# A four-layer MoE kernel: the work between layers taken part by part in four parts

## What was changed

Sum, sigmoid, `r`, transposes, copy and logits go in four parts of two tiles. A PSUM bank holds both halves of the channels of one part, and `xT` is laid out by part, so each part has one copy. The logits of a part stand behind the transposes of the next. VectorE alternates sums and products: sum 0, r 0, sum 1, r 1, sum 2, sum 3, r 2, r 3. In layer 0 only banks, layout and the number of logit groups change.

```diff
-        xT = route[:, NT * D:2 * NT * D].rearrange("p (c n) -> p c n", c=C)
+        xT = route[:, NT * D:2 * NT * D].rearrange("p (h c n) -> p h c n", h=PARTS, c=C)
-        xT_ps = [ps[0], ps[1], ps[4], ps[5]]
+        xT_ps = [ps[1], ps[4], ps[2], ps[3]]
...
+        def xT_tile(c, j):
+            tiles = NT // PARTS
+            return xT[:, j // tiles, c, j % tiles * P:(j % tiles + 1) * P]
...
                 def transpose_x(h):
                     pe.wait_ge(*((s_r, h + 1) if l == 0 else (s_xin, PARTS * l + h + 1)))
-                    first, tiles = h * NT // PARTS, NT // PARTS
+                    tiles = NT // PARTS
                     for c in range(C):
-                        for j in range(first, first + tiles):
-                            at = j % (NT // 2)
-                            mm = pe.transpose(xT_ps[j // (NT // 2) * 2 + c][:, at * P:(at + 1) * P], r_sb[:, j, c * P:(c + 1) * P], ident[:, :])
-                        if (first + tiles) % (NT // 2) == 0:
-                            mm.then_inc(s_xtr, 1)
-                def logits(half):
-                    pe.wait_ge(s_xTa, 4 * l + 2 * half + 2)
-                    for j in range(half * NT // 2, (half + 1) * NT // 2):
+                        for j in range(tiles):
+                            at = (c * tiles + j) * P
+                            mm = pe.transpose(xT_ps[h][:, at:at + P], r_sb[:, h * tiles + j, c * P:(c + 1) * P], ident[:, :])
+                    mm.then_inc(s_xtr, 1)
+                def logits(h):
+                    pe.wait_ge(s_xTa, PARTS * l + h + 1)
+                    for j in range(h * NT // PARTS, (h + 1) * NT // PARTS):
...
                     pe.wait_ge(s_gst, PAIRS_PER_LAYER * (l + 1))
-                    for h in range(PARTS):
-                        transpose_x(h)
                     if l == 1:
                         pe.wait_ge(s_const_dve, 2)
-                    logits(0)
-                    logits(1).then_inc(s_lg, 1)
+                    transpose_x(0)
+                    for h in range(1, PARTS):
+                        transpose_x(h)
+                        logits(h - 1)
+                    logits(PARTS - 1).then_inc(s_lg, 1)
...
-            def copy_xT(l, q):
-                sc.wait_ge(s_xtr, 4 * l + q + 1)
-                sc.activation(xT[:, q % 2, (q // 2) * 512:(q // 2) * 512 + 512], xT_ps[q][:, :], ACT.Copy).then_inc(s_xTa, 1)
+            def copy_xT(l, h):
+                sc.wait_ge(s_xtr, PARTS * l + h + 1)
+                sc.activation(xT[:, h, :, :], xT_ps[h][:, :].rearrange("p (c n) -> p c n", c=C), ACT.Copy).then_inc(s_xTa, 1)
...
                 if l:
-                    sigmoids(l)
-                    for q in range(4):
-                        copy_xT(l, q)
+                    sigmoid(l, 0)
+                    for h in range(1, PARTS):
+                        sigmoid(l, h)
+                        copy_xT(l, h - 1)
+                    copy_xT(l, PARTS - 1)
...
                 if l > 0:
-                    add_up(ve, l)
                     ve.wait_ge(s_gst, PAIRS_PER_LAYER * (l + 1))
-                    for h in range(PARTS):
-                        make_r(l, h)
+                    add_up(ve, l, 0)
+                    make_r(l, 0)
+                    add_up(ve, l, 1)
+                    make_r(l, 1)
+                    add_up(ve, l, 2)
+                    add_up(ve, l, 3)
+                    make_r(l, 2)
+                    make_r(l, 3)
```

More of the change, by code:

```diff
@@ L303, in token_part, with add_up @@
             return m[:, h * NT // PARTS:(h + 1) * NT // PARTS, :]
-        def add_up(ve, l):
-            for h in range(PARTS):
-                ve.wait_ge(s_accin[h], 32 * l)
-                ve.tensor_tensor(token_part(x_sb, h), token_part(x_sb, h), token_part(acc1, h), ALU.add).then_inc(s_xr, 1)
+        def xT_tile(c, j):
+            tiles = NT // PARTS
+            return xT[:, j // tiles, c, j % tiles * P:(j % tiles + 1) * P]
+        def add_up(ve, l, h):
+            ve.wait_ge(s_accin[h], 32 * l)
+            ve.tensor_tensor(token_part(x_sb, h), token_part(x_sb, h), token_part(acc1, h), ALU.add).then_inc(s_xr, 1)
         @block.sync
@@ L536, in transpose_x @@
                     pe.wait_ge(*((s_r, h + 1) if l == 0 else (s_xin, PARTS * l + h + 1)))
-                    first, tiles = h * NT // PARTS, NT // PARTS
+                    tiles = NT // PARTS
                     for c in range(C):
-                        for j in range(first, first + tiles):
-                            at = j % (NT // 2)
-                            mm = pe.transpose(xT_ps[j // (NT // 2) * 2 + c][:, at * P:(at + 1) * P], r_sb[:, j, c * P:(c + 1) * P], ident[:, :])
-                        if (first + tiles) % (NT // 2) == 0:
-                            mm.then_inc(s_xtr, 1)
-                def logits(half):
-                    pe.wait_ge(s_xTa, 4 * l + 2 * half + 2)
-                    for j in range(half * NT // 2, (half + 1) * NT // 2):
+                        for j in range(tiles):
[5 more added lines that the diff above has]
+                    for j in range(h * NT // PARTS, (h + 1) * NT // PARTS):
                         for c in range(C):
-                            mm = pe.matmul(lg_ps[:, j * E:(j + 1) * E], xT[:, c, j * P:(j + 1) * P], gw[l][:, c, :], start=(c == 0), stop=(c == C - 1))
+                            mm = pe.matmul(lg_ps[:, j * E:(j + 1) * E], xT_tile(c, j), gw[l][:, c, :], start=(c == 0), stop=(c == C - 1))
                     return mm
@@ L566, in shared_up @@
                         for c in range(C):
-                            mm = pe.matmul(to[:, 0:w], xT[:, c, j * P:(j + 1) * P], W[l][:, E, w1_at(c) + o:w1_at(c) + o + w],
+                            mm = pe.matmul(to[:, 0:w], xT_tile(c, j), W[l][:, E, w1_at(c) + o:w1_at(c) + o + w],
                                            start=(c == 0), stop=(c == C - 1))
@@ L596, in _ @@
                     logits(0)
+                    logits(1)
                     transpose_pair(Pair(0, 2))
@@ L600, in _ @@
                     transpose_x(3)
-                    logits(1).then_inc(s_lg, 1)
+                    logits(2)
+                    logits(3).then_inc(s_lg, 1)
                 else:
@@ L743, in stage, with sigmoid @@
                 sc.activation(to, bank[:, :].rearrange("p (j q) -> p j q", j=4), ACT.Copy).then_inc(s_gst, 1)
[L745 to L748, removed]
+            def sigmoid(l, h):
+                sc.wait_ge(*((s_x, 16) if l == 0 else (s_xr, PARTS * (l - 1) + h + 1)))
+                sc.activation(token_part(sg, h), token_part(x_sb, h), ACT.Sigmoid).then_inc(s_sg, 1)
             def squares(l, tiles):
@@ L772, in _ @@
             weigh(Pair(0, 1), 1)
-            sigmoids(0)
+            for h in range(PARTS):
+                sigmoid(0, h)
             stage(Pair(0, 0))
@@ L1202, in _ @@
                             pair_phase(Pair(l + 1, p), k)
-            add_up(ve, LAYERS)
+            for h in range(PARTS):
+                add_up(ve, LAYERS, h)
 def kernel(**inputs):
```

## What the kernel has to compute

```python
x = x + L1_ffn(L1_cond(x, k, v, w, u, time_emb))       # layers 0, 2, 3 alike

def cond(r, k, v, ...):
    ...                                 # num, den, tf do not depend on x
    base = sigmoid(r) * (num / maximum(den, 1e-08))
    return base * (0.8 + 0.2 * tf)

def ffn(x, gate_w, ...):                # here for layer 3
    router_logits = x @ gate_w          # 1024x256 @ 256xE, E = 16, 8, 16, 8
    topk_w, topk_i = top_k(softmax(router_logits), K)
    ...                                 # experts, weighted sum, shared expert in layers 2 and 3
```

## The kernel as it stood

| | |
|---|---|
| median of 3 runs | 821.43 us (817.14 to 826.77) |
| the profiled execution | 818.14 us, its span 816.4 us |
| PE busy | 593.6 us (73%) |
| DVE busy | 413.7 us (51%) |
| ACT busy | 320.1 us (39%) |
| POOL busy | 358.0 us (44%) |
| mean granted TensorE clock | 0.922 |

### Its profile

One profiled execution on the slowest core, in us unless ns is written; L12 is line 12 of the kernel. 1 busy time (PEld: TensorE's weight loads), 2 busy tenths in 40 slices (PEclk: granted clock), 3 DMA queues, 4 the chain that ended last, 5 costly groups with the idle time before them and its releaser, 6 DMA issues.

```text
span 816.4 us, 10317 instructions
## 1 busy us (share of the span) xinstructions
PE 593.6 (73%) x2440; PEld 371.1 (45%) x2452; DVE 413.7 (51%) x851; ACT 320.1 (39%) x758; POOL 358.0 (44%) x282
## 2 busy tenths in 40 slices
PE   0033169999999551787764968889739999999991
PEld 0032135566666351344444535555434656565660
DVE  6997846767677125566643726557126112121221
ACT  4322044655544240565542446665423222222210
POOL 3201047787777403276660325887702302444332
PEclk9999999999999855899995899989958999999996
DMA  7980334665655561587746155766595201232317
GB/s 242 435 247 0 107 107 104 123 126 105 124 105 114 88 202 42 102 221 193 194 54 207 46 157 123 177 152 173 77 340 189 73 26 28 40 53 40 46 21 179
DMA packets 68373, 105.78 MB, mean 130 GB/s; under 512 B 12496, under 2 KB 57136, under 8 KB 67680
## 3 DMA queue, kind: packets, MB, share of 16 engines
q1 hardware_dynamic: 44512, 71.78, 26.5%
q0 software_dynamic: 23808, 33.35, 24.3%
HBM read 73.42 MB, written 31.68 MB: 129 GB/s over the span
## 4 chain that ended last, share of the span: by engine, by line
PE 33%; DMA 8%; DVE 6%; issue 6%; POOL 5%; ACT 4%; SPq 1%; ACTq 0%; POOLq 0%; DVEq 0%
PE ps L669 13%; PE ps L692 6%; PE ps L567 5%; PE ps L584 3%; POOL acc_dram L492 3%; DMA acc_dram<-yb,idx_map 2%; DMA route<-acc_dram 2%; POOL xg L483 2%; DMA xg<-xin_dram,idx_map 2%; DMA route<-in_fsideT 2%; PE ps L650 2%; DVE route L925 2%; PE ps L680 1%; SPq L369 1%; ACT L858 1%
## 5 line engine op out<-in xcount | busy, mean ns | idle before, releaser
L492 POOL DMA_INDIRECT acc_dram<-yb,idx_map x124 | 203.5, 1641 | 214.1 <-ACT yb L886 184.6
L669 PE MATMUL ps<-arena,tT 128*128 x588 | 265.9, 582 | 0.8 <-issue 0.2
L483 POOL DMA_INDIRECT xg<-xin_dram,idx_map x124 | 129.6, 1045 | 74.4 <-DVE idx_map L1142 37.9
L692 PE MATMUL ps<-arena,aT 128*128 (+1 forms) x588 | 155.0, 388 | 0.0
L669 PEld LDWEIGHTS ps<-arena,tT 128*128 128x128 f32 x588 | 108.0, 196 | 79.4 <-issue 70.0
L692 PEld LDWEIGHTS ps<-arena,aT 128*128 128x128 f32 (+1 forms) x588 | 100.2, 191 | 19.7 <-issue 11.4
L925 DVE TENSOR_TENSOR act<-s,ps 128x176 f32<-128x176 f32 (+2 forms) x85 | 39.9, 469 | 127.1 <-ACT s L858 93.0
L858 ACT ACTIVATE s<-ps 128x256 f32<-128x256 f32 (+2 forms) x124 | 50.2, 405 | 134.7 <-PE ps L669 134.6
L886 ACT ACTIVATE yb<-ps,xg 128x256 f32<-128x256 f32 x124 | 58.8, 474 | 92.5 <-PE ps L692 86.9
L650 PE MATMUL ps<-ident,xg 128*128 128x128 f32 x248 | 51.3, 290 | 47.7 <-ACT tT L848 25.9
L650 PEld LDWEIGHTS ps<-ident,xg 128*128 128x128 f32 x248 | 30.9, 145 | 75.9 <-issue 56.6
(11 more groups left out here) (164 smaller groups left out, 693.4 us busy)
## 6 DMA issues: line engine op xcount, KB each, us to landing
arena<-in_w SPq DMA_DIRECT2D x18, 768.0 KB, 5.3
arena<-in_w SPq DMA_DIRECT2D x4, 3072.0 KB, 20.1
arena<-in_w SPq DMA_DIRECT2D x17, 480.0 KB, 5.5
arena<-in_w SPq DMA_DIRECT2D x1, 6144.0 KB, 20.3
xin_dram<-route SPq DMA_DIRECT2D x4, 1024.0 KB, 4.6
acc_dram<-x_sb SPq DMA_DIRECT2D x4, 1024.0 KB, 7.4
x_sb<-acc_dram SPq DMA_DIRECT2D x16, 256.0 KB, 4.6
route<-acc_dram SPq DMA_DIRECT2D x16, 256.0 KB, 5.3
```

Of the source, the lines that this page charges most:

```text
L483: pool.indirect_dma_start(out=xg[:, q, 0:ly.row], out_offset=None, in_=xin_dram[l], in_offset=bass.IndirectOffsetOnAxis(ap=idx_map[:, r:r ...
L492: pool.indirect_dma_start(out=acc_dram[l][q], out_offset=bass.IndirectOffsetOnAxis(ap=idx_map[:, r:r + 1].bitcast(U32), axis=0), in_=yb[:, ...
L669: mm = pe.matmul(to[:, 0:w], tT[:, g % 2, c, :], W[l][:, bass.ds(e, 1), w1_at(c) + o:w1_at(c) + o + w].rearrange("p o n -> p (o n)"), star ...
L692: mm = pe.matmul(y_ps[g % 2][:, 0:D], aT[0:w, g % 2, j, :], W[l][0:w, bass.ds(e, 1), w2_at(j):w2_at(j) + D].rearrange("p o n -> p (o n)"), ...
```

## Timing with the edit

Faster: a run takes 0.6% less time than it did.

The changed kernel takes 815.77 us (median of 20 runs, 810.47 to 822.79), the kernel before 821.38 us (20 runs, 814.37 to 830.18). The ratio is 0.994, its 95% interval 0.9915 to 0.9965: 2.9 to 7.0 us faster, 4.9 in the middle. Each ratio in this document is of the fast executions alone, those within 1.5% of the fastest of the same kernel, while the medians are of all. The profiled execution took 815.25 us.

The account below looks back on a forecast made before the run. Nothing was taken as bound by throughput where the change acts, only a chain of waits at three layer boundaries. Savings of 3.4 + 1.9 + 2.0 = 7.3 us gave 814.1 us, range 809 to 820.

Parts of the forecast that it names:

- Boundary 1, a saving of 3.4 us: First layer boundary: with eight transposes and 24 logits left behind the last sum, the logits end near 302.0, saving about 3.4 us.
- Everything behind the logits shifts whole: Behind the logits at each boundary: all later work moves earlier by the full saving, because the routing waits for the logits.
- Boundaries 2 and 3, 1.9 and 2.0 us: Second and third layer boundaries: logits end at 445.7 instead of 447.6, saving 1.9 us; the third, same shape, given 2.0.
- if its clock still rises near 443.9: Boundary 2, TensorE: condition that the granted clock still rises near 443.9 us though work now comes in pieces; saving 1.9 us.
- The last sixteen logits: Boundary 2, TensorE: the final logit matmuls, behind the last transposes, were to take 1.9 us with the clock risen.
- The strongest case against it: Boundaries 2 and 3: broken-up start delays the clock's rise, logits cost 0.21 us each; about 822 us; no separate chance given.

## Afterwards

### Why the prediction was right in its range, and where two steps of it missed

The prediction gave 814.1 us (809 to 820) and a saving of 7.3; measured are 815.77 us and a saving of 5.6 between medians, 4.9 by the ratio (2.9 to 7.0).

- The main cause of the gain: half of the products and transposes now run before the last of four loads has arrived, and a quarter of the logits while it is being summed. In the old order (four sums, four products, 16 transposes, 32 logits) all of them waited. Each of the six boundaries traced in the new order, in three kernels without matmuls that fill waits, took 8.17 to 8.65 us from the last sum to the logits. The old order, in four such kernels, took 8.63 to 8.89 us where TensorE's clock rose from 0.50 during the burst (four of nine boundaries), and 11.75 where it did not (five of nine). So a boundary gains about 3.5 us or almost nothing, as the clock falls out in the old order. Averaged over these traces the logits come 3.6, 1.3 and 1.2 us nearer at boundaries 1, 2 and 3, an estimate of 6.1 us from few traces, beside the measured 2.9 to 7.0.
- Boundary 1, a saving of 3.4 us: right. The old order had run at 0.50 there, and the length went from 11.75 to 8.17 us, 3.58 less.
- "Everything behind the logits shifts whole" is the second step that missed, at boundary 1. In the two profiled executions the shift was whole up to the first matmuls on gathered rows (26.37 us behind the fourth sum, against 29.91), but the first expert block was done only 1.71 us nearer to it. The clock stood at 0.50 for about 7 us behind those matmuls (until near 326), and before for about 4 us (until near 327), which is most likely where the rest was given back. With the new order at boundary 1 alone the first block came 3.3 us nearer, so what is given back differs between executions.
- Boundaries 2 and 3, 1.9 and 2.0 us: the step that failed is "if its clock still rises near 443.9", the rise behind the transposes that the trace of before shows. In the changed kernel it did not come before the logits were done. The last sixteen logits were priced at 1.9 us and took 3.43, and the length to the logits was 8.36 and 8.40 us, only 0.30 and 0.23 less than in the profiled execution before.
- That the first expert block in these two executions still came 1.37 and 1.84 us nearer, close to the forecast, is in good part luck. At boundary 3 about 1.6 of the 1.84 us are the shared expert's first eight matmuls, 4.98 us against 6.59, because the clock came back earlier there. The order of work is not shown to be the reason: in a kernel with the old order at boundary 3 they took 5.24 us, and with the new order at boundaries 2 and 3 alone the first blocks came only 0.94 and 0.48 us nearer.
- The strongest case against it had the broken-up start hold the clock down and eat both savings and 3 to 5 us more. Its first half happened. Its price was wrong: at 0.50, two groups of transposes and 24 logits behind the last sum still end about when all of the old work does with the clock risen (8.36 to 8.65 us against 8.63 to 8.89). And a broken start is not what it takes. With the interleaving on TensorE alone, started in one piece as late as before, the clock stayed at 0.50 at all three boundaries and the kernel became slower, 826.08 us against 820.77. Interleaving without the early start costs; with it, it pays.
- Banks, layout and the single copy of each part were given no price, and none shows: alone they measured 822.31 us against 820.35, ratio 0.9991 (0.9955 to 1.0027). The medians leave room for a small cost.
- What the clock withholds: with matmuls for nothing that fill TensorE's waits, the changed kernel took 807.31 us (four runs) against 820.77 before (ratio 0.9812, 0.9761 to 0.9863), and the length at boundary 1 fell from 8.17 to 5.07 us.

The Trainium skill, page "TensorE: Matmul & The Clock Gate", Part 1, says that "the default state is throttled, and activity releases the throttle". In the kernel before, about 18 us of idle ahead of each burst and 0.50 at its start agree with it. One measurement does not: with the logits interleaved on TensorE alone, TensorE was busy without a gap for 10 us behind 18.6 us of idle, and the granted clock stayed at 0.50.

What stays open is the share of each boundary. The new order at boundary 1 alone gave a ratio of 1.0003 (0.9972 to 1.0035), at 2 and 3 alone 0.9961 (0.9925 to 0.9997). And nine boundaries are few to say how often the clock rises in the old order; at boundary 1 it did in none of three. Nor is it shown what sets the moment at which the clock comes back behind the logits.

### What to carry to other kernels

Where a chain waits for loads that land one after the other, move each part's whole chain into the waits, on every engine at once; doing so on TensorE alone gained nothing here and cost 5 us. Price TensorE's work behind an idle stretch at both clocks, 0.50 and 1.00, and look at which the trace of before happened to show: a rise seen once is not promised. If such a burst lies on the path, filling the waits with wide matmuls may be worth more than its order: on top of the change it gave 8.5 us between medians of separate sets of runs, one of them of four runs only, against 5.6 for the change. In the old order the same filling gave 3.0 us, as the clock fell again among the 32 logits in a row.

### What the runs showed of the hardware that was not expected

- TensorE fully busy with narrow fp32 matmuls (128x8 and 128x16) did not hold the clock at 1.00: in the kernel before with its waits filled, the clock was 0.98 in 298 to 300 us and 0.50 in the next 2 us, both fully busy.
- Those matmuls cost the same at 8 and at 16 columns: eight take 1.71 to 1.73 us at 0.50, and 0.96 at 1.00.
- The same order of work after about the same idle time (17.9 to 18.1 us) raised the clock in one profiled execution and not in another: the old order at boundary 2 took 8.66, 11.76 and 8.89 us in three kernels. That is 3 us of one run's time, and may be one reason, not shown here, why runs of one kernel spread by 10 us and more.
